# Third attention of a four-layer kernel: the residual by a transfer, more chunks summed on TensorE, fewer by transfers

## What was changed

In blocks 0 to 2 of the third attention (the last block keeps its chunks):

- TensorE sums 8 chunks where it summed 4, the transfers 8 (4 in each chain) where they summed 12. GpSimd's share stays at 16 chunks, but other ones, and its last is chunk 31 where it was 28.
- The residual is added by an accumulating transfer, issued by GpSimd, into `x2`; gamma is applied by ScalarE as it copies the weighed values out of PSUM. The last block keeps its residual on VectorE, as a plain addition.
- The denominators come a slot later, the spreading of the inverses and the division a further one. The plan of the maxima's slots leaves less room for other work.

```diff
-DEN_LAG = {1: 5, 3: 5}
-INVERT_LAG, SPREAD_LAG, DIVIDE_LAG = 1, 2, 3
+DEN_LAG = {1: 5, 3: 6}
+INVERT_LAG, SPREAD_LAG, DIVIDE_LAG = 1, {1: 2, 3: 3}, {1: 3, 3: 4}
 TENSOR_CHUNKS = {
...
-                 3: [[16, 29, 30, 31]] * (BLOCKS - 1) + [[27, 29, 30, 31]]}
+                 3: [[10, 13, 16, 19, 22, 25, 28, 30]] * (BLOCKS - 1) + [[27, 29, 30, 31]]}
...
-    first, end = (7, CHUNKS - 8) if last_block else (QUEUE_START[L], CHUNKS - 4)
-    return chunks_where(lambda c: first <= c < end and c % (2 * CHAINS) == (3, 1)[chain])
...
+QUEUE_CHUNKS = {0: [[[3, 7, 11, 15, 19, 23, 27], [5, 9, 13, 17, 21, 25]]] * (BLOCKS - 1) + [[[], []]],
+                1: [[[], []]] * BLOCKS,
+                3: [[[5, 11, 17, 23], [8, 14, 20, 26]]] * (BLOCKS - 1) + [[[7, 11, 15, 19, 23], []]]}
...
-OTHER_WORK = {0: {3: 2.6, 10: 1.1, 17: 1.1, 20: 0.6, 22: 0.6, 23: 0.6, 25: 0.6}, 3: {6: 2.6, 8: 2.8}}
+OTHER_WORK = {0: {3: 2.6, 10: 1.1, 17: 1.1, 20: 0.6, 22: 0.6, 23: 0.6, 25: 0.6}, 3: {7: 2.6, 10: 1.1}}
...
-        rows = start + 30 if j else end + 1
+        rows = start + (31 if L == 3 else 30) if j else end + 1
...
-                sp.wait_ge(z_ready, j + 1)
+                if j < BLOCKS - 1:
+                    sp.wait_ge(z_added, 16 * (j + 1))
+                else:
+                    sp.wait_ge(z_ready, 1)
                 sp.dma_start(out[0, :, bank(j)], x2[:, bank(j)]).then_inc(stored, 16)
...
+            def add_residual(j):
+
+                pool.wait_ge(divided[3], j + 1)
+                pool.dma_start(x2[:, bank(j)], zt[:, :], accum_op=ALU.add).then_inc(z_added, 16)
+
+            residuals = {divide_slot(3, j): j for j in range(BLOCKS - 1)}
...
+                if slot - 1 in residuals:
+                    add_residual(residuals[slot - 1])
...
+            def scaled_copy(dst, src):
+                return act.activation(dst, src, ACT.Identity, scale=v(V_GAMMA))
...
-                    take_weighted(act, act_copy, slot, L)
+                    take_weighted(act, act_copy if L == 0 else scaled_copy, slot, L)
...
+                if L == 3 and j:
+
+                    dve.wait_ge(z_added, 16 * j)
...
                 tt(zt[:, :], unnorm[:, :], ps_d[:, :], ALU.mult).then_inc(divided[3], 1)
+                if j < BLOCKS - 1:
+                    return
                 dve.wait_ge(divided[3], j + 1)
-                stt(x2[:, bank(j)], zt[:, :], v(V_GAMMA), x2[:, bank(j)], ALU.mult, ALU.add).then_inc(z_ready, 1)
+                tt(x2[:, bank(j)], zt[:, :], x2[:, bank(j)], ALU.add).then_inc(z_ready, 1)
```

More of the change, by code:

```diff
@@ L86 @@
 CHAINS = 2
[L87 to L94, removed]
-    first, end = (7, CHUNKS - 8) if last_block else (QUEUE_START[L], CHUNKS - 4)
-    return chunks_where(lambda c: first <= c < end and c % (2 * CHAINS) == (3, 1)[chain])
-QUEUE_CHUNKS = {L: [[chained(L, j, chain) for chain in range(CHAINS)] for j in range(BLOCKS)] for L in LAYERS}
+QUEUE_CHUNKS = {0: [[[3, 7, 11, 15, 19, 23, 27], [5, 9, 13, 17, 21, 25]]] * (BLOCKS - 1) + [[[], []]],
+                1: [[[], []]] * BLOCKS,
+                3: [[[5, 11, 17, 23], [8, 14, 20, 26]]] * (BLOCKS - 1) + [[[7, 11, 15, 19, 23], []]]}
 POOL_CHUNKS = {L: [[c for c in range(CHUNKS)
@@ L156 @@
 MIDDLE = START[1] + STEPS
-MIDDLE_WORK = MIDDLE + DEN_LAG[1] + DIVIDE_LAG
+MIDDLE_WORK = MIDDLE + DEN_LAG[1] + DIVIDE_LAG[1]
 TILES_AT = MIDDLE_WORK + 16
@@ L169, in divide_slot @@
 def divide_slot(L, j):
-    return block_end(L, j) + (DEN_LAG[L] + DIVIDE_LAG if L else 2 if j == BLOCKS - 1 else 3)
+    return block_end(L, j) + (DEN_LAG[L] + DIVIDE_LAG[L] if L else 2 if j == BLOCKS - 1 else 3)
 def maxima_before(j):
@@ L511, in program @@
         z_ready = sem("z_ready")
+        z_added = sem("z_added")
         max_ready = sems("max_ready", (0, 3))
@@ L1251, in _ @@
                         weigh(*before)
-                    for after, what in ((0, denominators), (SPREAD_LAG, spread_inverses)) if L else ():
+                    for after, what in ((0, denominators), (SPREAD_LAG[L], spread_inverses)) if L else ():
                         done = slot - START[L] - DEN_LAG[L] - after
```

## The computation

```python
def _L3_conv_ref(x, wq, wk, wv, gamma):
    xf = x.reshape(B, C, H * W)
    f = jnp.einsum('kc,bcn->bkn', wq, xf)
    g = jnp.einsum('kc,bcn->bkn', wk, xf)
    h = jnp.einsum('oc,bcn->bon', wv, xf)
    scores = jnp.einsum('bkn,bkm->bnm', f, g)
    beta = jax.nn.softmax(scores, axis=1)
    o = jnp.einsum('bcn,bnm->bcm', h, beta)
    return (gamma[0] * o + xf).reshape(B, C, H, W)
```

## Where the time went without the edit

| | before |
|---|---|
| time, median of 3 runs | 823.56 us (822.04 to 893.72) |
| the profiled execution's own time | 821.54 us |
| span of its slowest core | 819.8 us |
| spans of the 8 cores | 816.0 to 819.8 us |
| TensorE busy (share of the span) | 752.9 us (92%) |
| VectorE busy | 508.9 us (62%) |
| ScalarE busy | 597.3 us (73%) |
| GpSimd busy | 589.8 us (72%) |
| third attention's chunks run | from about 600 us to the end |

### One profiled run, no edit

The page is one execution under the profiler, slowest core; times in us unless marked ns, Lnnn a source line. Parts: engine busy times, 40 slices in busy tenths (PEclk is TensorE's granted clock), DMA queues, the critical chain, the costliest instruction groups (busy, mean ns, idle before and its releaser), DMA issues.

```text
span 819.8 us, 13075 instructions; the slowest of 8 cores (816.0 to 819.8 us)
## 1 busy us (share of the span) xinstructions
PE 752.9 (92%) x4908; PEld 220.3 (27%) x4908; DVE 508.9 (62%) x752; ACT 597.3 (73%) x850; POOL 589.8 (72%) x407
## 2 busy tenths in 40 slices
PE   3889999999989979999999999976989989989997
PEld 1343333333332322221122221242322222222222
DVE  7688878768726566069420031388859879788362
ACT  0576676676687689999999999655747657657674
POOL 8707789779769866969979777501059797799595
PEclk9899999999999999999999999999979999999999
DMA  5112844935820000000000000000007727458242
GB/s 141 33 26 79 170 88 108 181 67 133 171 53 1 20 1 21 1 1 0 1 1 1 0 1 1 1 1 2 1 26 148 135 85 150 88 129 167 52 84 46
DMA packets 17631, 49.49 MB, mean 60 GB/s; under 512 B 3104, under 2 KB 5792, under 8 KB 17568
## 3 DMA queue, kind: packets, MB, share of 16 engines
q0 software_dynamic: 11520, 41.95, 24.8%
q1 hardware_dynamic: 6048, 6.70, 3.0%
HBM read 2.90 MB, written 1.05 MB: 5 GB/s over the span
## 4 chain that ended last, share of the span: by engine, by line
PE 58%; POOL 11%; issue 11%; DVE 11%; ACT 8%; DMA 1%; ACTq 0%; POOLq 0%; SPq 0%; DVEq 0%
PE ps_o L1117 19%; PE ps_s L1063 10%; PE ps_o L1092 9%; POOL sum_p L702 9%; PE ps_m L1210 6%; ACT probs L876 4%; PE ps_s L1210 3%; PE ps_d L1130 3%; DVE sim L1276 2%; ACT sim L896 2%; ACT probs L901 1%; DVE maxes L1281 1%; PE ps_d L964 1%; PE ps_d L1161 1%; POOL sum_v L722 1%
## 5 line engine op out<-in xcount | busy, mean ns | idle before, releaser
L702 POOL TENSOR_TENSOR sum_p<-sum_p,probs 128x1024 f32<-128x1024 f32 x166 | 419.6, 2528 | 49.9 <-ACT probs L876 24.2
L901 ACT ACTIVATE probs<-ps_s 128x512 f32<-128x512 f32 x512 | 276.8, 596 | 133.4 <-PE ps_s L1063 126.6
L1117 PE MATMUL ps_o<-probs,values 128*64 128x512 f32 x1024 | 279.5, 625 | 13.9 <-ACT probs L876 9.6
L1281 DVE TENSOR_REDUCE maxes<-ps_m 128x1 f32<-128x512 f32 x252 | 167.2, 684 | 31.3 <-PE ps_m L1210 28.1
L1063 PE MATMUL ps_s<-q,k 128*128 128x512 f16 x512 | 155.4, 384 | 4.5 <-ACT probs L901 2.9
L896 ACT ACTIVATE sim<-ps_s 128x1024 f32<-128x1024 f32 x128 | 130.1, 1094 | 7.2 <-PE ps_s L1063 7.0
L876 ACT ACTIVATE probs<-sim 128x2048 f32<-128x2048 f32 x63 | 124.9, 1983 | 1.9 <-POOL sum_p L702 1.9
L1281 DVE TENSOR_REDUCE maxes<-ps_s 128x1 f32<-128x512 f32 x132 | 90.5, 686 | 24.7 <-PE ps_s L1210 16.3
L1210 PE MATMUL ps_m<-k,q 96*128 96x512 f16 (+1 forms) x252 | 86.4, 390 | 3.3 <-DVE maxes L1281 2.5
L1543 DVE TENSOR_TENSOR sum_v<-sum_v,probs 128x1024 f32<-128x1024 f32 x29 | 56.6, 1953 | 50.7 <-ACT probs L876 34.2
L1092 PE MATMUL ps_o<-probs,values 128*32 128x256 f32 x1024 | 82.4, 393 | 0.3 <-ACT unnorm L767 0.3
(11 more groups left out here) (228 smaller groups left out, 717.5 us busy)
## 6 DMA issues: line engine op xcount, KB each, us to landing
sum_v<-probs POOLq DMA_DIRECT2D x80, 512.0 KB, 4.9
xin<-in_x SPq DMA_DIRECT2D x4, 256.0 KB, 7.6
out<-x SPq DMA_DIRECT2D x4, 256.0 KB, 3.5
q<-high SPq DMA_DIRECT2D x28, 32.0 KB, 1.9
k<-high SPq DMA_DIRECT2D x28, 32.0 KB, 1.9
x<-in_convn SPq DMA_DIRECT2D x1, 576.0 KB, 9.7
q<-low SPq DMA_DIRECT2D x14, 32.0 KB, 1.9
k<-low SPq DMA_DIRECT2D x14, 32.0 KB, 2.3
```

The source lines that it names most:

```text
L702: tt(total[:, :], other, probs_of(L, g), ALU.add).then_inc(pool_sum[L], 1)
L901: act.activation(probs_of(L, g)[:, bank(t)], landing(score_bank(L, g, t)), ACT.Exp)\
L1117: mm = pe.matmul(ps_o[half(t), :], values[L][:, c, :], probs_of(L, g)[:, bank(t)], start=(c == 0), stop=(c == CHUNKS - 1))
L1281: dve.tensor_reduce(maxes[:, at:at + 1], landing(max_bank(L, i)), AX.X, ALU.max).then_inc(max_taken[L], 1)
```

## Expected

The prediction took TensorE to set the pace, standing only at query-block ends where VectorE's chain holds it. It summed 5.7 - 5 - 3 = about -2.3 us, from 823.56 to 821 us, range 814 to 829.

## On the chip

The kernel now needs 0.68% more time.

The kernel became slower: 829.26 us (median of 4 runs, 828.57 to 847.75) against 823.85 us, a ratio of 1.0068 with a 95% interval of 1.0048 to 1.0088, or about 5.6 us. The profiled execution of the changed kernel has its slowest core at 827.7 us and its fastest at 820.3 us, where before they stood at 819.8 and 816.0 us: the cores have moved later and apart.

A forecast was written before the change was run, and what follows sets the result against it.

The forecast's parts named there:

- the one that put the later slot there at nothing: Last block of the third attention: the prediction's sum has no term for the denominators coming a slot later.
- The strongest way to the other side: Waits stay, as inverses, spreading and GpSimd bring new ones; 5.7 us stand in full: about 829 us; no own chance given.
- The 6.5 us: TensorE's waits at query-block ends for maxima, GpSimd's parts and inverses, taken as over two and a half blocks.
- the wait for the inverses, 1.6 us, which the prediction had stay: TensorE's wait for inverses at the block ends, 1.6 us, expected to remain after the change.
- The step that had the sums of TensorE cost 5.7 us, all on the path: Blocks 0 to 2: four more chunk sums each on TensorE, 12 at 0.48 us, add 5.7 us, all on the path.
- The step that had 5 us of waits and another 3 us of short stalls go: TensorE's waits at block ends shrink by 5 us; fewer slots with a third maximum save an estimated 3 us more.
- the predicted sum of -2.3 us: Net over blocks 0 to 2: 5.7 us added, 5 and 3 us removed, about -2.3 us.

## Looking back

### Why the prediction was wrong

- **What decided the outcome is missing from the prediction.** It looked at blocks 0 to 2, which the diff rewrites, and took the slot's delay of the denominators as harmless. The main cause of the loss is in the last block, and the step that failed is the one that put the later slot there at nothing: VectorE's first sum there goes into a buffer that the denominators of block 2 must have read. Taken a slot later, they let that sum end 11.3 us after the end of block 2 in place of 8.5 us, two of the six buffers of exponentials stay taken, ScalarE waits 4.4 us for VectorE in place of 0.5, and the last block takes 55.1 us in place of 50.0. Giving that sum a buffer of its own brought the changed kernel from 829.26 to 825.19 us and the last block to 51.4 us. With the later slots alone, in the kernel before, the last block took 52.3 us.
- **A smaller part of the last block's loss came by chance of timing.** Its fourth accumulating transfer took 6.1 us in place of 4.6, with a packet of the instruction queue passing meanwhile on all eight cores, and ScalarE waited 1.7 to 3.4 us for it. Two kernels with VectorE's own buffer and the same last block show what that is worth: where the packet met this transfer it took 6.0 us and the block 51.4, where it came at another time 4.5 and 49.7 us. The prediction has no such term; it is read from traces, and no run moved the packet on purpose.
- **The strongest way to the other side named the right time, 829 us, for the wrong reason.** It had the waits at the ends of the blocks stay and the added sums stand in full. Those waits went (6.5 us of TensorE's waits for maxima, parts and inverses before, none after, with 2.1 us of new ones for the shifted queries), and the sums didn't stand in full. The 6.5 us were read over three block ends, not two and a half blocks, and the wait for the inverses, 1.6 us, which the prediction had stay, went too.
- **The step that had the sums of TensorE cost 5.7 us, all on the path, was too large.** With the chunks alone put back, 2.5 us came back in block 0 and nothing in blocks 1 and 2, although they hold eight of the twelve sums. In those two blocks the old list of twelve transfers, in the changed kernel, made ScalarE wait 13.9 us for transfers on one core; in the kernel before, without the residual's transfer and the later slots, the same list made it wait for none. In the changed kernel the heavier TensorE work and the lighter list cancel there. In block 0 they don't.
- **The step that had 5 us of waits and another 3 us of short stalls go was right in kind, and its size can be judged only in part.** With the residual put back on VectorE, with room for it in the plan, blocks 1 and 2 took 2.1 us more each, so the move of the residual was worth 4.2 us over the two. Net of everything they gained 1.6 and 1.2 us, where two thirds of the predicted sum of -2.3 us would be 1.5 us for the two. About half of that gain is TensorE's clock, which had fallen there before the change on some cores and held after it; the prediction had no such term. Block 0 has no residual of this attention ahead of it, so it bore its four sums without a gain, and the last block's gain, if there was one, was buried.
- **Nothing was set aside for the clock.** The kernel before had the granted clock at 1.00 through the last block on all cores. After the change it was down to 0.88 on the slowest core, on which it fell after the standstill from the late sum and again after that from the late transfer. Cores whose clock held took 52.9 and 53.1 us for the last block, the slowest 57.7 us, and the slowest core is the metric.

With VectorE's sum in its own buffer and block 0 with its old chunks, the kernel took 820.03 us, 0.9960 of the time before (0.9937 to 0.9982). That this lies near the 821 us predicted for the change itself is a coincidence: it is another kernel, and the 1.7 us that go with the fourth transfer are in it. What stayed open is when the clock falls. Once VectorE's sum is late, the last block takes 52.3 to 55.7 us from kernel to kernel on the mean of the cores, with the same first standstill of 1.7 us in each, and the clock falls after it on none of the eight cores in one kernel and on seven in another.

### What to carry to other kernels

- When a step is moved to a later slot, look for whoever waits for the buffers that it frees, in the next stage too, where the diff changes nothing. Here a slot of 1.4 us held back one sum, and a spare buffer gave 4.1 us back.
- Compare two kernels stretch by stretch, from landmarks that the change does not shift. The total of 5.6 us was +1.0, +2.4, -1.6, -1.2, +5.1 and -0.1 us, and the run that put the chunks back told the truth only by its blocks.
- Added work on the busiest engine costs its length only where that engine doesn't already wait for what the same edit relieves: here in block 0 and not in blocks 1 and 2.
- Two kernels with the same code in a stretch can still differ there: here by 1.7 us, by which transfer met a packet of the instruction queue. Compare when single transfers land before you credit a gain to an edit.

### What the runs showed of the hardware

- The same VectorE sum of 128x1024 elements took 1.22 us beside an idle GpSimd and 2.56 us when it began beside one of GpSimd's sums. When one engine's sum comes therefore sets how long it takes: of the 1.48 us that the two shared, it lost 1.34 us.
- An accumulating transfer of 512 KB took 4.5 to 4.6 us from issue to landing with the queue otherwise quiet, and 6.1 us on the mean (5.3 to 6.5 on eight cores) when it was the last block's fourth and a packet of the queue for instructions passed meanwhile. It isn't lengthened by every such packet: with the later slots alone the third took 4.6 us with one. Issued just behind the residual's transfer, it took 5.6 us.
- A single wait of 1.61 us for ScalarE, late in the kernel after a long busy stretch, was followed by weighings at half the rate, 1.98 us in place of 1.08. A standstill of 1.7 us at one and the same place was followed by a fall of the clock on four of the eight cores and not on the others. In the last block the granted clock ranged from 0.88 to 1.00 over eight cores that run the same program, and their block times from 57.7 to 52.9 us with it.
